# Sharing the norm rows of four stage openings between DVE and ACT, turning the router products into quarters, and moving layer 1's router chain to the front of DVE's queue

## The diff under test

In the four openings the row of one tile in four is still made on DVE; the other three are made on ACT as `rstd * x + shift`, with shift = -mean * rstd from a small new DVE instruction. The low half of a quarter is put between the other DVE work instead of behind all of it, and the router products of a quarter follow its low half on PE, with the transposes of later quarters between them. The recurrence takes the new rows only. In layer 1's experts the router chain is moved ahead of the two multiplications on DVE, the copies of the turned gates ahead of the low half, and the exponential ahead of the first high half on ACT. The diff, cut to its core (semaphore names, allocations, `ln_lo_vector` by quarter and the calls in layer 3 left out):

```diff
@@ -104,15 +105,24 @@
                           n.rstd[:, t:t + 1], ALU.subtract, ALU.mult).then_inc(n.sem["rows_ready"], 1)
-def ln_rows_vector(dve, g, n, src):
-
-    ln_stats_vector(dve, n, src, 0)
-    ln_stats_vector(dve, n, src, 1)
-    for c in range(2, NCH):
-        ln_stats_vector(dve, n, src, c)
-        ln_scale_vector(dve, n, src, c - 2)
-    ln_scale_vector(dve, n, src, NCH - 2)
-    ln_scale_vector(dve, n, src, NCH - 1)
+def ln_shift_vector(dve, n, src, c):
+    t = slice(c * TPC, (c + 1) * TPC)
+    dve.wait_ge(n.sem["rstd_ready"], c + 1)
+    dve.scalar_tensor_tensor(out=n.shift[:, t], in0=n.mv[:, c * 2 * TPC:(c + 1) * 2 * TPC].rearrange("p (t s) -> p t s", s=2)[:, :, 0],
+                             scalar=-1.0, in1=n.rstd[:, t], op0=ALU.mult, op1=ALU.mult).then_inc(n.sem["shift_ready"], 1)
+    t = (c + 1) * TPC - 1
+    dve.tensor_scalar(n.rows[:, t * D:(t + 1) * D], src[:, t * D:(t + 1) * D], n.mv[:, t * 2:t * 2 + 1],
+                      n.rstd[:, t:t + 1], ALU.subtract, ALU.mult).then_inc(n.sem["rows_dve"], 1)
+def ln_rows_scalar(act, n, src, c):
+    act.wait_ge(n.sem["shift_ready"], c + 1)
+    for t in range(c * TPC, (c + 1) * TPC - 1):
+        last = act.activation(n.rows[:, t * D:(t + 1) * D], src[:, t * D:(t + 1) * D], ACT.Identity, bias=n.shift[:, t:t + 1],
+                              scale=n.rstd[:, t:t + 1])
+    last.then_inc(n.sem["rows_act"], 1)
...
-def ln_tensor(pe, g, n):
-
+def ln_turn_tensor(pe, g, n, c):
+    pe.wait_ge(n.sem["rows_act"], c + 1)
+    pe.wait_ge(n.sem["rows_dve"], c + 1)
+    for j in range(TPC):
+        t = c * TPC + j
+        last = pe.transpose(bank(g, c)[:, j * D:(j + 1) * D], n.rows[:, t * D:(t + 1) * D], g.ident[:, :])
+    last.then_inc(n.sem["turned"], 1)
+def ln_hi_scalar(act, g, n, c, whole=None):
+    act.wait_ge(n.sem["turned"], c + 1)
+    if whole is not None:
+        act.activation(whole[:, c * CH:(c + 1) * CH], bank(g, c), ACT.Copy)
+    act.activation(n.hi[:, c * CH:(c + 1) * CH], bank(g, c), ACT.Copy).then_inc(n.sem["hi_ready"], 1)
...
+def ln_scalar(act, g, n, src, whole=None):
+    ln_rows_scalar(act, n, src, 0)
+    for c in range(1, NCH):
+        ln_rows_scalar(act, n, src, c)
+        ln_hi_scalar(act, g, n, c - 1, whole)
+    ln_hi_scalar(act, g, n, NCH - 1, whole)
+def ln_router_vector(dve, g, n, r, m, src, has_bias, bias):
+    ln_stats_vector(dve, n, src, 0)
+    ln_stats_vector(dve, n, src, 1)
+    ln_shift_vector(dve, n, src, 0)
+    ln_stats_vector(dve, n, src, 2)
+    ln_shift_vector(dve, n, src, 1)
+    router_split_vector(dve, r, has_bias)
+    ln_stats_vector(dve, n, src, 3)
+    ln_lo_vector(dve, g, n, 0)
+    ln_shift_vector(dve, n, src, 2)
+    ln_lo_vector(dve, g, n, 1)
+    ln_shift_vector(dve, n, src, 3)
+    split_weights_hi(dve, m.sem, m.w_hi, m.raw, 0, 0, bias)
+    ln_lo_vector(dve, g, n, 2)
+    ln_lo_vector(dve, g, n, 3)
+def ln_router_tensor(pe, g, n, r, where):
+    ln_turn_tensor(pe, g, n, 0)
+    ln_turn_tensor(pe, g, n, 1)
+    pe.wait_ge(r.sem["w_lo"], 1)
     for c in range(NCH):
-        pe.wait_ge(n.sem["rows_ready"], TPC * (c + 1))
-        for j in range(TPC):
-            t = c * TPC + j
-            last = pe.transpose(bank(g, c)[:, j * D:(j + 1) * D], n.rows[:, t * D:(t + 1) * D], g.ident[:, :])
-        last.then_inc(n.sem["turned"], 1)
-
-
-def ln_scalar(act, g, n, whole=None):
-
-    for c in range(NCH):
-        act.wait_ge(n.sem["turned"], c + 1)
-        if whole is not None:
-            act.activation(whole[:, c * CH:(c + 1) * CH], bank(g, c), ACT.Copy)
-        act.activation(n.hi[:, c * CH:(c + 1) * CH], bank(g, c), ACT.Copy).then_inc(n.sem["hi_ready"], 1)
-
-
-def ln_lo_vector(dve, g, n):
-
-    for c in range(NCH):
-        dve.wait_ge(n.sem["hi_ready"], c + 1)
-        dve.tensor_tensor(n.lo[:, c * CH:(c + 1) * CH], bank(g, c), n.hi[:, c * CH:(c + 1) * CH].bitcast(F32),
-                          ALU.subtract).then_inc(n.sem["lo_ready"], 1)
-
+        router_logits_tensor(pe, g, n, r, where, c)
+        if c + 2 < NCH:
+            ln_turn_tensor(pe, g, n, c + 2)
...
-def router_tensor(pe, g, n, r, where):
-
-
-    pe.wait_ge(r.sem["w_lo"], 1)
-    for t in range(B):
-        if t % TPC == 0 and n.sem:
-            pe.wait_ge(n.sem["lo_ready"], t // TPC + 1)
+def router_logits_tensor(pe, g, n, r, where, c):
+    if n.sem:
+        pe.wait_ge(n.sem["lo_ready"], c + 1)
+    for t in range(c * TPC, (c + 1) * TPC):
         tok = slice(t * D, (t + 1) * D)
         out = bank(g, where)[:, t * 2 * E:(t + 1) * 2 * E]
         pe.matmul(out, n.hi[:, tok], r.w_both[:, :], start=True, stop=False, skip_group_check=True)
         last = pe.matmul(out[:, 0:E], n.lo[:, tok], r.w_both[:, 0:E], start=False, stop=True, skip_group_check=True)
-    last.then_inc(r.sem["logits"], 1)
+    if c == NCH - 1:
+        last.then_inc(r.sem["logits"], 1)
+def router_tensor(pe, g, n, r, where):
+    pe.wait_ge(r.sem["w_lo"], 1)
+    for c in range(NCH):
+        router_logits_tensor(pe, g, n, r, where, c)
...
     else:
         silu(0, 0, 0, 0)
         silu(0, 0, 1, 0)
+        router_scalar(act, r, kind)
         split_hi(0, 0, 0, 0)
-        router_scalar(act, r, kind)
         over_experts_loop(act, E, body_output)
...
         hidden((0, 0, 0), (0, 0, 1))
         over_experts_loop(dve, E, body_input)
     else:
+        router_vector(dve, g, r, kind, where)
         multiply(0, 0, 0, 0)
         multiply(0, 0, 1, 0)
+        turn_gates_vector(dve, g, r)
         split_lo(0, 0, 0, 0)
-        router_vector(dve, g, r, kind, where)
-        turn_gates_vector(dve, g, r)
         over_experts_loop(dve, E, body_output)
...
         def _(dve):
-            ln_rows_vector(dve, g, n, g.x)
-            router_split_vector(dve, r, kind == "bias")
-            split_weights_hi(dve, m.sem, m.w_hi, m.raw, 0, 0)
-            ln_lo_vector(dve, g, n)
+            ln_router_vector(dve, g, n, r, m, g.x, kind == "bias", None)
             gated_vector(dve, g, r, m, kind, GATE0)
             add_vector(dve, g, a, g.x, g.x)
...
         def _(dve):
             dve.memset(states[:, :, 0], 0.0).then_inc(s["zero"], 1)
-            ln_rows_vector(dve, g, n, g.x)
+            ln_stats_vector(dve, n, g.x, 0)
+            ln_stats_vector(dve, n, g.x, 1)
+            for c in range(2, NCH):
+                ln_shift_vector(dve, n, g.x, c - 2)
+                ln_stats_vector(dve, n, g.x, c)
+            ln_shift_vector(dve, n, g.x, NCH - 2)
+            ln_shift_vector(dve, n, g.x, NCH - 1)
...
             for c in range(NCH):
                 act.activation(chunk(kv, c), chunk(ctxt, c), ACT.Square).then_inc(s["kv"], 1)
             for c in range(NCH):
+                ln_rows_scalar(act, n, g.x, c)
+            for c in range(NCH):
                 act.wait_ge(s["ret"], c + 1)
                 act.activation(chunk(part_hi, c), chunk(ret, c), ACT.Copy).then_inc(s["ret_hi"], 1)
```

More of the change, by code:

```diff
@@ L79, in ln_alloc @@
     n.rstd = sb(nc, ctx, p + "ln_rstd", B)
+    n.shift = sb(nc, ctx, p + "ln_shift", B)
     n.rows = sb(nc, ctx, p + "ln_rows", T)
@@ L82, in ln_alloc @@
     n.lo = sb(nc, ctx, p + "xn_lo", T, F32R)
-    n.sem = sems(nc, p + "ln_", "stats_done aggr_done var_ready rstd_ready rows_ready turned hi_ready lo_ready")
+    n.sem = sems(nc, p + "ln_", "stats_done aggr_done var_ready rstd_ready shift_ready rows_act rows_dve turned hi_ready lo_ready")
     return n
@@ new lines, in ln_hi_scalar, with ln_lo_vector @@
+def ln_hi_scalar(act, g, n, c, whole=None):
[3 more added lines that the diff above has]
+    act.activation(n.hi[:, c * CH:(c + 1) * CH], bank(g, c), ACT.Copy).then_inc(n.sem["hi_ready"], 1)
+def ln_lo_vector(dve, g, n, c):
+    dve.wait_ge(n.sem["hi_ready"], c + 1)
+    dve.tensor_tensor(n.lo[:, c * CH:(c + 1) * CH], bank(g, c), n.hi[:, c * CH:(c + 1) * CH].bitcast(F32),
+                      ALU.subtract).then_inc(n.sem["lo_ready"], 1)
@@ L791, in _ @@
         def _(pe):
-            ln_tensor(pe, g, n)
-            router_tensor(pe, g, n, r, GATE0)
+            ln_router_tensor(pe, g, n, r, GATE0)
             dense_tensor(pe, g, n, r, m, 1, E - 1)
@@ L798, in _ @@
         def _(act):
-            ln_scalar(act, g, n)
+            ln_scalar(act, g, n, g.x)
             router_scalar(act, r, "all")
@@ L804, in _ @@
         def _(dve):
-            ln_rows_vector(dve, g, n, g.x)
-            router_split_vector(dve, r, False)
-            split_weights_hi(dve, m.sem, m.w_hi, m.raw, 0, 0, m.bias)
-            ln_lo_vector(dve, g, n)
+            ln_router_vector(dve, g, n, r, m, g.x, False, m.bias)
             dense_vector(dve, g, r, m, 1, "all", GATE0)
@@ L1119, in _ @@
         def _(act):
-            ln_scalar(act, g, n, m.x_all if m.gate_input else None)
+            ln_scalar(act, g, n, g.x, m.x_all if m.gate_input else None)
             gated_scalar(act, g, r, m, kind)
@@ L1339, in _ @@
         def _(pe):
-            ln_tensor(pe, g, n)
+            for c in range(NCH):
+                ln_turn_tensor(pe, g, n, c)
```

## The program it belongs to

```python
x = x + _L1_xattn_ref(_layernorm(x), ...)     # recurrence
x = x + _L1_ffn_ref(_layernorm(x), ...)       # 8 experts, top 2
x = x + _L2_ffn_ref(_layernorm(x), ...)       # 8 experts, top 2, biased choice
x = x + _L3_ffn_ref(_layernorm(x), ...)       # softmax gate of one expert

def _L1_ffn_ref(x, router_w, up_proj, down_proj):
    logits = jnp.einsum('nh,eh->ne', xt, router_w)
    probs = jax.nn.softmax(logits, axis=-1)
    scores, expert_idx = jax.lax.top_k(probs, TOP_K)
    scores = scores / jnp.sum(scores, axis=-1, keepdims=True)
    gate = zeros.at[tokens, expert_idx].add(scores)
    h = jnp.einsum('nh,ehd->end', xt, up_proj)
    hidden = jax.nn.silu(h[..., :D]) * h[..., D:]
    out_e = jnp.einsum('end,edh->enh', hidden, down_proj)
    return jnp.einsum('ne,enh->nh', gate, out_e)
```

## Baseline

| | |
|---|---|
| time, median of 3 runs | 1365.34 us (1363.63 to 1366.71) |
| profiled execution, own time and span | 1363.58 us, 1361.8 us |
| busy PE, DVE, ACT, POOL | 1166.4, 913.0, 685.8, 418.7 us |
| layer 1 recurrence: first statistics to the first scan | 489.89 to 500.03 us |
| layer 1 experts: first statistics to the transposes of the gates | 664.70 to 697.01 us |
| granted TensorE clock from 664.6 to 699.0, from 699.0 to 730.0 | 0.57, 0.98 of full speed |
| layer 2 experts: first statistics to first use of the logits | 923.41 to 941.83 us |
| layer 3 experts: first statistics to first use of the logits | 1305.78 to 1324.23 us |

### Profiler output for the unedited kernel

One profiled execution on the slowest core, in us unless ns is written; L12 is line 12 of the kernel. 1 busy time (PEld: TensorE's weight loads), 2 busy tenths in 40 slices (PEclk: granted clock), 3 DMA queues, 4 the chain that ended last, 5 costly groups with the idle time before them and its releaser, 6 DMA issues. The chain is left out here.

```text
span 1361.8 us, 22040 instructions
## 1 busy us (share of the span) xinstructions
PE 1166.4 (86%) x7681; PEld 830.9 (61%) x7681; DVE 913.0 (67%) x1764; ACT 685.8 (50%) x1235; POOL 418.7 (31%) x447
## 2 busy tenths in 40 slices
PE   4999999499999829999669977994899999889967
PEld 3888787377777614444445553663677777546655
DVE  3777777388888894222568963656688888836556
ACT  3666665257778513222236623551555555345525
POOL 3433332233434320000215533642222232136521
PEclk8999999789999958999779976995899999979969
DMA  5000000010100000000000010001000000000001
GB/s 149 2 1 2 1 1 1 36 32 16 31 15 0 1 10 0 1 1 0 18 6 18 6 20 0 2 2 50 17 17 17 16 16 1 12 1 2 2 17 32
DMA packets 16600, 19.58 MB, mean 14 GB/s; under 512 B 6784, under 2 KB 12800, under 8 KB 16512
## 3 DMA queue, kind: packets, MB, share of 16 engines
q1 hardware_dynamic: 15648, 16.19, 4.0%
q10 hardware_dynamic: 864, 2.23, 0.5%
HBM read 17.36 MB, written 1.05 MB: 14 GB/s over the span
## 5 line engine op out<-in xcount | busy, mean ns | idle before, releaser
L988 DVE TENSOR_TENSOR f_h_lo<-f_h,f_h_hi 128x512 fp32r<-128x512 f32 x128 | 124.4, 972 | 21.6 <-ACT f_h_hi L921 18.4
L1802 DVE TENSOR_REDUCE a_top<-psum 128x8 f32<-128x1024 f32 x64 | 78.4, 1225 | 85.6 <-PE psum L1565 85.6
L623 DVE TENSOR_TENSOR f_h_lo<-f_h,f_h_hi 128x512 fp32r<-128x512 f32 x144 | 118.5, 864 | 25.1 <-ACT f_h_hi L602 24.8
L913 ACT ACTIVATE f_silu<-psum 128x512 f32<-128x512 f32 x128 | 76.1, 595 | 88.5 <-PE psum L69 88.4
L593 ACT ACTIVATE f_h<-psum,f_bias 128x512 f32<-128x512 f32 x144 | 97.7, 687 | 38.1 <-PE psum L69 37.7
L67 PE MATMUL psum<-f_h_hi,f_w_hi 128*128 128x512 f32 (+1 forms) x272 | 109.5, 403 | 5.6 <-DVE f_h_lo L988 4.9
L981 DVE TENSOR_TENSOR f_h<-f_silu,psum 128x512 f32<-128x512 f32 x128 | 87.4, 683 | 35.8 <-ACT f_silu L913 34.4
L68 PE MATMUL psum<-f_h_lo,f_w_hi 128*128 128x512 f32 (+1 forms) x272 | 106.5, 392 | 0.0
L69 PE MATMUL psum<-f_h_hi,f_w_lo 128*128 128x512 f32 (+1 forms) x272 | 106.2, 390 | 0.0
L1966 POOL TENSOR_TENSOR a_probs<-a_probs,a_rden 128x1024 f32<-128x1024 f32 x32 | 60.9, 1902 | 146.7 <-DVE a_rden L2252 146.7
L1695 ACT ACTIVATE a_probs_t<-psum 128x1024 f32<-128x1024 f32 x64 | 65.6, 1025 | 78.7 <-PE psum L1581 78.7
(11 more groups left out here) (308 smaller groups left out, 3063.9 us busy)
## 6 DMA issues: line engine op xcount, KB each, us to landing
f_raw<-in_f_w SPq DMA_DIRECT2D x9, 514.5 KB, 3.6
f_raw<-in_f_w SPq DMA_DIRECT2D x8, 544.0 KB, 3.5
a_qk<-in_a_w ACTq DMA_DIRECT2D x4, 512.0 KB, 7.5
f_raw<-in_f_w SPq DMA_DIRECT2D x8, 192.0 KB, 2.3
x_rows<-in_x SPq DMA_DIRECT2D x4, 256.0 KB, 9.7
ctxt<-in_ctx_t SPq DMA_DIRECT2D x4, 256.0 KB, 9.1
out_x<-x_rows SPq DMA_DIRECT2D x1, 1024.0 KB, 5.1
a_probs_t<-in_pick_expert SPq DMA_DIRECT2D x1, 512.0 KB, 3.6
```

The source lines that it names most:

```text
L623: dve.tensor_tensor(m.h_lo[q][:, h], m.h[q][:, h], m.h_hi[q][:, h].bitcast(F32), ALU.subtract).then_inc(s[f"h_lo{q}"], 1)
L988: dve.tensor_tensor(m.h_lo[q][0:size, h], m.h[q][0:size, h], m.h_hi[q][0:size, h].bitcast(F32), ALU.subtract).then_inc(s[f"h_lo{q}"], 1)
```

## On the chip

Change in run time: -0.76%.

| | before | after |
|---|---|---|
| time, median of 5 runs each | 1365.93 us (1363.63 to 1366.71) | 1352.42 us (1350.39 to 1357.69) |
| ratio | | 0.9924, 95% interval 0.9904 to 0.9944 |
| span of the profiled execution | 1361.8 us | 1348.8 us |
| busy DVE, ACT | 913.0, 685.8 us | 903.6, 705.2 us |

A forecast was written before the change was run, and what follows sets the result against it. No engine is full in the openings; a chain through the queues bounds them. Gains of 5.8 + 1.9 + 1.0 + 1.5 = 10.2 us, all on the path, led to a forecast of 1355 us, range 1351 to 1359.5.

The forecast's parts named there:

- Layer 1's logits 1.9 us earlier: Layer 1's experts, opening: with products run by quarters, the last router product falls near 680.8, 1.9 us earlier.
- the way to a slower kernel: Openings: each quarter's longer round trip costs more than the hidden products; 3 us lost in each of three, 1370 us; chance 0.04.
- The chain 8.3 us earlier, of which 5.8 us arrive: Layer 1's router chain: starts 8.3 us earlier, but ACT holds its exponential, so gates and expert loop come 5.8 us earlier.
- the prediction's 686.4: Layer 1's experts, ACT: about when both Silus end, before a 1.28 us table load and the exponential near 687.8.
- Layer 3: 1.9 us: Layer 3's experts, opening: it keeps its order behind the logits and gains 1.9 us.
- Layer 2: 1.0 us: Layer 2's experts, opening: ACT also copies each quarter whole, so the gain is about 1.0 us.
- The recurrence: 1.5 us: Recurrence opening: DVE is released from twelve rows but pays four shifts and waits for POOL, gaining 1.5 us.

## Looking back

### Why the prediction was right

The prediction added four gains, 5.8 us in layer 1's experts, 1.9 in layer 3's, 1.0 in layer 2's and 1.5 in the recurrence, to 10.2 us and said 1355 us. The ratio stands for 10.4 us (7.6 to 13.1), and the median of 1352.42 us lies in the stated range, though two of the five runs (1350.39 and 1350.58 us) lie just under it. By the stages of the two traces the four gains are 11.3 us. That the forecast sum meets the ratio to a few tenths is luck: the terms were off in both directions, as told below, and the interval is 5 us wide. The cause is the one it named: **the openings are chains through the queues, and two waits in them were cut. In three expert layers half of the router products now run while norm rows are still made; in layer 1 the router chain no longer waits on DVE behind the first expert's work.** With layer 1's router chain moved alone the kernel took 0.9955 of the time before; with the four openings changed alone, 0.9948; with both, 0.9924. In the traces the gates of layer 1's experts come 6.4 us sooner after the start of their stage, and in the other three openings the first scan or the logits come 0.8 to 2.3 us sooner. Point by point:

- *Layer 1's logits 1.9 us earlier.* Measured: the last router product starts 15.75 us after the stage's first statistics instead of 17.65. This is right to the tenth. The overlap brings it, and shared rows without the overlap do not: with the rows still on ACT but all products put behind all transposes, the logits came at 19.1 us instead of 16.1, later than the 18.05 us that DVE reached making the rows by itself, and the time was 0.997 of before instead of 0.9924. Whether the overlap would gain as much with all rows left on DVE was not run. A quarter of rows now makes the round DVE, ACT, PE, ACT, DVE, and the last row is ready 1.5 us later than before. That is the loss which the prediction named as the way to a slower kernel; it is real and is more than paid by the hidden products.
- *The chain 8.3 us earlier, of which 5.8 us arrive.* The chain started 8.4 us earlier. The exponential was to be held by the second Silu and a table load of 1.28 us. It was: DVE stood 2.21 us before the instruction that needs the exponential. The gates came 6.4 us earlier, because the second Silu ended about half a microsecond sooner than assumed (21.2 us after the first statistics, where the prediction's 686.4 stands for 21.7). Some 0.3 us of this lie in the prediction's placing: the Silu of the kernel before (687.37 + 0.60), moved by the 1.9 us, ends after 21.4. The other 0.2 us go with TensorE's clock and are luck: the granted clock was 0.51 from the first up-projection to 683.46 and 1.00 from there to 684.60, so that the products shortened 3.5 us after the first of them, and in the kernel before 3.9 us after it. In the six traces that moment lies between 3.0 and 4.7 us. Where it was 4.7, with the changed kernel delayed by 5.8 us, the same Silu ended after 21.6 us and the gates came 6.0 us earlier than before. The Trainium skill (ScalarE: Activation LUTs, "What ACT_TABLE_LOAD costs") gives about 1.28 us for such a load and a drain of about 1.38 us on top. The trace agrees with the load, and shows no drain: Silu ended at 685.19 and the exponential began at 686.50, 1.31 us later.
- *Layer 3: 1.9 us.* Too small. Its stage is 2.8 to 3.1 us shorter in every kernel that has the overlap (53.03, 53.13 and 53.04 us, against 56.02, 55.92 and 56.08 without it). The logits gave 2.3 us, and the gates' transposes start 2.6 us sooner (20.48 against 23.09 us), because the clock rose sooner too: before the change, the up-projection's products were down from 0.63 to 0.39 us only 4.25 us after the first of them; after it (to 0.40 us), 3.1 us after it. The last 0.4 us were not traced.
- *Layer 2: 1.0 us.* The logits came 0.8 us sooner in each of the three kernels with the overlap (17.6 us after the first statistics, against 18.4), and the gates 0.8 to 0.9 us sooner, so the term was a little too large. The stage as a whole was 1.02 us shorter between the two traces; by the three kernels with the overlap (260.11, 259.00 and 259.05 us) and the two that keep the old opening (261.13 and 261.14) it is 1.7 us, but the three differ among themselves by 1.1 us behind the same opening.
- *The recurrence: 1.5 us.* The scans on DVE start 8.3 us after the first statistics in all four kernels with the new rows, and 10.1 in the two without: 1.8 us. The stage gave 1.1 us between the two traces; the mean of the four (173.72, 174.41, 172.92 and 174.25 us) is 1.7 us under that of the two (174.81 and 176.23), which differ by 1.4 us with the same code.

The price of a row on ACT was the unstated weak spot: the prediction gives none. Three rows take 1.26 us there, 0.42 us each, where DVE takes 0.26 us in a row of twelve (3.16 us). The Trainium skill (the same section) gives 186 ns plus 0.833 ns a column for such an instruction, 93 ns for each operand that is read per partition, and an overlap of 93 ns between neighbours; three of 128 columns with two such operands are then an estimate of 1.25 us, and the trace agrees. The dearer rows cost little here, since the later ones lie beside the products of earlier quarters.

### What to carry to other kernels

In a stage opening look for the block of small instructions that stands alone on its engine, and feed it by parts as soon as the first part is ready; the overlap is what pays, and moving work to an idle engine without it can lengthen the chain. Work that a later block waits for goes first in an in-order queue, but count what the move meets next: here the chain started 8.4 us sooner and only 6.4 us arrived, because ACT's queue held its exponential. When a change spans several stages, measure each from its own start: a trace of identical code can differ by microseconds in stages that nobody touched.

### What the runs showed of the hardware that was not expected

Layer 2's attention, whose instructions are the same in every kernel, took between 128.64 and 132.03 us in six traces, and its length went with the granted clock of TensorE from 16 to 20 us after its first statistics: 128.64 us at 0.82, 128.66 at 0.84, 130.20 at 0.59, 131.17 at 0.50, 131.93 at 0.50 and 132.03 at 0.50. In that stretch PE is busy for all of its 4 us in every trace, and the clock is at one of two levels, 1.2 or 2.4 GHz; a granted figure between 0.50 and 1.00 is the mean of a stretch that has both, and the kernels differ in when the clock changes. Earlier, from 8 to 12 us, PE had been busy for 2.40 of 4 us at a granted 1.00 in the changed kernel and at 0.88 in the delayed one; from 12 to 16 us it was busy for 3.66 and 4.00 us, at 0.76 and 0.50. Neither part of the change decides it: the changed kernel had 128.64 us, the same kernel delayed by 5.8 us had 132.03. So 2.5 of the 13.0 us between the two spans came from there, and no run ties them to the change. What sets the moment of the rise was not found; that a later start alone brings it about was not shown, for the 128.66 us were seen at a start of 789.30 us and 131.93 at 789.74. Layer 3's attention, also unchanged, scattered from 119.71 to 122.57 us.
